# The experts' last product with its operands exchanged: tokens by channels instead of channels by tokens

## The chip, the cores and the metric

The kernel runs on one core of one Trainium2 chip. The metric is device time in microseconds, the median of the runs shown. A core has five engines with a queue each: PE (matrix products into PSUM), DVE (vector), ACT (activations), POOL (general) and SP, which here issues the DMAs. They meet only at semaphores.

## The reference

One transformer layer on x of 8 batches, 512 tokens and 128 channels in float32: 16-head causal attention whose weights are a sparsemax instead of a softmax, then a mixture of 8 experts with the best 2 per token, and one shared expert. Each half ends in a residual sum and a layer norm. What the change concerns is the experts' part:

```python
def _swiglu(x, w1, w2, w3):
    return jax.nn.silu(x @ w1) * (x @ w3) @ w2
# out[token] = shared swiglu + sum over the 2 chosen experts of gate * swiglu_e
x = _layernorm(x + attention(x))
x = _layernorm(x + out_of_experts(x))
```

The kernel computes all 8 experts for all tokens and multiplies by gates that are zero where an expert was not chosen.

## The kernel before

The program works on four things at once. In stage s of the loop in `schedule` (line 199) it makes the scores and the thresholds tau of batch s+1 (names in the code: c), the attention of batch s (b), the residual, the norm and the choice of experts of batch s-1 (f), and the experts of batch s-2 (o); it also projects batch s+2 (p). `schedule` writes one list of items by hand, each engine takes from it the items it has a function for, and works them in that order. A small planner (`Order`) keeps a model of when PE and DVE would be done, from the costs in its tables, and places score products (`scores`) between the other items with `fill`, when a score bank should be free. There are 8 batches, so the stages 2 to 6 have all parts that matter here; stage 7 has no further scores and runs the experts of batch 6 between the attention items of batch 7, in a fixed order; stages 8 and 9 hold what is left of batches 6 and 7.

The experts of a batch are 18 tiles: 9 experts (the shared one and 8) for each of two halves of 256 tokens. For tile j, `up` on PE makes two products of 256 columns, ACT makes silu and a copy, POOL (DVE for the last two batches) multiplies the two into `hid`, with channels of the hidden layer on partitions and tokens along the row, and POOL multiplies by the gate. Two tiles later `down` on PE adds the tile into one PSUM bank, `o_ps`. In a middle stage that bank is `t_ps[1]`, the second of two banks that attention uses for its transposed scores; for the last two batches it is `s_ps[2]`. `down` has the weights `wd` as its stationary operand and `hid` as the moving one, so the sum stands as channels by tokens.

The norm wants tokens on partitions. So `copy_out` on ACT copies the bank to `o_t`, `turn_out` on PE transposes it in four pieces into the bank `work`, and `sum_out` on DVE adds the residual `x1` and takes the statistics for the norm; POOL makes the deviation of them and `scale_out` on ACT scales, and SP stores. `copy_out` stands right ahead of attention in the list, `turn_out` after its second item and `sum_out` after its fourth, except in stage 7, where all three stand ahead.

In attention, `transposed` makes 40 products per batch alternately into `t_ps[0]` and `t_ps[1]`. Its second item (n == 1) waits until `copy_out` has read `t_ps[1]`. ACT applies the threshold with a Relu into `p_t`, POOL masks what lies on the diagonal (`mask`, line 647), and `times_v` multiplies by v into `y_ps`. After the last one, ACT copies `y_ps`, `project_y` (line 806) multiplies by the output weights, and SP is let go to load the stacks `q_st` and `k_st` for the batch two further on (`load_stacks`, lines 540 and 542). DVE finds the largest eight of each part of a score row (line 1003), and after the last score it sorts them (`thresholds`, from line 1023) to find tau.

## Time and profile before

| what | us |
|---|---|
| time, median of 3 runs | 934.33 (933.47 to 934.68) |
| span of the profiled execution, first to last instruction | 932.8 |
| PE busy | 625.2 |
| DVE busy | 641.4 |
| POOL busy | 405.7 |
| ACT busy | 374.5 |

Times in the profile are counted from the first instruction. A matmul's busy time runs from its start until its result is through, so that consecutive matmuls overlap, and their pace is read from one start to the next. A float32 product shows as two loads and two matmuls. "Idle" ahead of an instruction is its engine's, with the instruction or transfer that ended it.

### The profile page before, as it was taken

Reading aid. Unit: us, or ns where it says so; the run is one execution under the profiler, and the core shown is the slowest. Engines: PE = TensorE matmul, PEld = TensorE weight load, DVE = VectorE, ACT = ScalarE, POOL = GpSimd, SP = SyncE. Lnnn points to the kernel's source line nnn. Section 1 sums busy time; section 2 is a strip of 40 time slices with the busy share of each in tenths; the row PEclk is TensorE's granted clock in tenths of the full one; section 3 lists DMA queues with packets and bytes.
Section 4 is the critical chain, followed back from the end, with each engine's and each line's share of the span. In section 5 each row is a group of like instructions: output and inputs, shape, how many; then the busy total and the mean of one; then the engine's idle time right before and its main releaser. Section 6 shows DMA issues by size and latency. Waiting matters only on the chain. (4 is left out here: it accounts for less than half of the span.)

```text
span 932.8 us, 12827 instructions
## 1 busy us (share of the span) xinstructions
PE 625.2 (67%) x3780; PEld 359.7 (39%) x3781; DVE 641.4 (69%) x2613; ACT 374.5 (40%) x817; POOL 405.7 (43%) x555
## 2 busy tenths in 40 slices
PE   3067129804987398758976897689761987779575
PEld 1033014301534164336444643454440634547264
DVE  6049967984699478966896689768965789632132
ACT  2020005601563157424742475247520563366543
POOL 4010012501247363675348435943490625954323
PEclk9999999955699799998979899989895999989968
DMA  5112000111031000410041004100310011020020
GB/s 152 76 57 80 34 3 24 35 72 44 12 119 75 35 15 24 155 73 15 24 148 79 15 24 142 80 19 14 144 80 3 15 46 57 2 104 12 1 103 11
DMA packets 30204, 51.82 MB, mean 56 GB/s; under 512 B 4272, under 2 KB 26928, under 8 KB 26928
## 3 DMA queue, kind: packets, MB, share of 16 engines
q1 hardware_dynamic: 30128, 50.94, 15.5%
q8 instruction: 31, 0.51, 0.2%
q14 instruction: 45, 0.37, 0.1%
HBM read 42.02 MB, written 8.52 MB: 54 GB/s over the span
## 5 line engine op out<-in xcount | busy, mean ns | idle before, releaser
L1003 DVE MAX8 top<-s_ps 128x8 f32<-128x64 f32 (+4 forms) x1920 | 312.4, 235 | 147.5 <-PE s_ps L738 145.9
L736 PE MATMUL s_ps<-k_st,q_st 72*128 72x128 bf16 (+3 forms) x512 | 156.3, 347 | 96.6 <-DMA k_st<-k_parts 80.3
L919 ACT ACTIVATE p_t<-t_ps 128x512 f32<-128x512 f32 x320 | 181.1, 596 | 83.6 <-PE t_ps L784 79.0
L647 POOL TENSOR_SCALAR_AFFINE_SELECT p_t<-p_t 128x512 f32<-128x512 f32 x128 | 98.6, 784 | 145.3 <-ACT p_t L919 140.2
L784 PE MATMUL t_ps<-q_st,k_st 75*128 75x384 bf16 (+3 forms) x512 | 122.6, 314 | 13.3 <-ACT p_t L919 10.5
L690 POOL TENSOR_TENSOR hid<-hid,gate 128x256 f32<-128x256 f32 x128 | 108.1, 845 | 43.7 <-DVE hid L1184 23.5
L736 PEld LDWEIGHTS s_ps<-k_st,q_st 72*128 72x128 bf16 x512 | 53.6, 106 | 189.6 <-DMA k_st<-k_parts 82.7
L676 POOL TENSOR_TENSOR hid<-silu,lin 128x256 f32<-128x256 f32 x108 | 103.6, 960 | 50.3 <-ACT lin L947 50.0
L738 PE MATMUL s_ps<-mask_q,ident 128*128 128x128 bf16 x512 | 116.8, 245 | 0.0
L797 PE MATMUL y_ps<-p_t,v_pad 128*32 128x512 f32 (+3 forms) x1024 | 95.9, 476 | 17.9 <-POOL p_t L647 17.9
L854 PE MATMUL t_ps<-hid,wd 128*128 128x256 f32 x216 | 73.0, 421 | 41.9 <-POOL hid L690 40.7
L903 ACT COPY tau_t<-misc 64x128 f32<-64x128 f32 x8 | 2.1, 259 | 176.8 <-PE misc L769 176.8
L784 PEld LDWEIGHTS t_ps<-q_st,k_st 75*128 75x128 bf16 x512 | 44.1, 102 | 55.3 <-ACT p_t L919 35.2
L615 POOL TENSOR_TENSOR tau_rest<-tau_t,tau_parts 64x128 f32<-64x128 f32 x8 | 3.4, 422 | 139.5 <-ACT tau_parts L905 139.5
L854 PEld LDWEIGHTS t_ps<-hid,wd 128*128 128x128 f32 x216 | 37.3, 196 | 66.9 <-POOL hid L690 61.1
L738 PEld LDWEIGHTS s_ps<-mask_q,ident 128*128 128x128 bf16 x512 | 56.1, 109 | 10.8 <-issue 4.7
L604 POOL TENSOR_TENSOR rest<-rest,parts 128x512 f32<-128x512 f32 x16 | 18.5, 1156 | 76.2 <-ACT parts L885 76.2
L946 ACT ACTIVATE silu<-work 128x256 f32<-128x256 f32 x54 | 20.7, 384 | 75.5 <-PE work L846 44.4
L797 PEld LDWEIGHTS y_ps<-p_t,v_pad 128*32 128x32 f32 x1024 | 25.1, 114 | 60.8 <-issue 38.9
L1184 DVE TENSOR_TENSOR hid<-silu,lin 128x256 f32<-128x256 f32 x36 | 16.1, 446 | 46.3 <-ACT lin L947 44.8
L946 ACT ACTIVATE silu<-t_ps 128x256 f32<-128x256 f32 x54 | 20.8, 384 | 64.3 <-POOL hid L690 35.1
L1021 DVE TENSOR_TENSOR m_b<-m_a 128x1024 f32<-128x1024 f32 (+1 forms) x32 | 39.3, 1230 | 0.0
(149 smaller groups left out, 1028.4 us busy)
## 6 DMA issues: line engine op xcount, KB each, us to landing
gate<-gates_t SPq DMA_DIRECT2D x16, 1024.0 KB, 5.8
q_st<-q_parts SPq DMA_DIRECT2D x24, 384.0 KB
k_st<-k_parts SPq DMA_DIRECT2D x8, 1152.0 KB
q_parts<-parts SPq DMA_DIRECT2D x24, 128.0 KB, 6.6
k_parts<-parts SPq DMA_DIRECT2D x24, 128.0 KB, 6.6
x_in<-in_L_attn_x SPq DMA_DIRECT2D x8, 256.0 KB, 2.7
x_res<-in_L_attn_x SPq DMA_DIRECT2D x8, 256.0 KB, 2.8
out<-f_summed SPq DMA_DIRECT2D x8, 256.0 KB, 2.2
```

The costliest lines, as they stand in the source:

```text
L647: last = nc.gpsimd.affine_select(out=on_diagonal, in_=on_diagonal, compare_op=ALU.is_ge, fill=0.0, base=0, pattern=[[0, 4], [1, P]], chann ...
L676: product = nc.gpsimd.tensor_tensor(h[:], silu[j % 2][:], lin[j % 2][:], ALU.mult)
L690: nc.gpsimd.tensor_tensor(h3, h3, gate[half][:, :, k - 1, :], ALU.mult).then_inc(hid_ready, 1)
L736: nc.tensor.matmul(bank[:, 0:w], q_st[p][0:KROWS, h * T + qt * P:h * T + qt * P + P], k_st[p][0:KROWS, h * T:h * T + w], start=True, stop= ...
L738: nc.tensor.matmul(bank[:, w - P:w], ident16[:], mask_q[:, T - P:T], start=False, stop=True).then_inc(s_ready, 1)
L784: last = nc.tensor.matmul(bank[:, col:col + w], k_st[p][0:KTAU, h * T + kt * P:h * T + kt * P + P], q_st[p][0:KTAU, h * T + kt * P:h * T + ...
L797: last = nc.tensor.matmul(y_ps[32 * j:32 * j + 32, kt * P:T], v_pad[:, kt, 4 * j + g, :], p_t[blk][:, j, at:at + w], start=(g == 0 and blk ...
L854: nc.tensor.matmul(o_ps[:, half * HALF:(half + 1) * HALF], wd[:, k, :], hid[j % (LAG + 1)][:], start=k == 0, stop=k == NJ - 1).then_inc(do ...
L919: nc.scalar.activation(dst, src, ACT.Relu).then_inc(p_ready, 1)
L946: nc.scalar.activation(silu[j % 2][:], bank[:, 0:HALF], ACT.Silu).then_inc(up_act, 1)
L1003: last = nc.vector.max(top[:, r, k, :], s_ps[(b.n * ROWSETS + r) % SBANKS][:, k:w:count])
L1021: link(nc.vector.tensor_tensor(d[:, :, 1, :], s[:, :, 0, :], s[:, :, 1, :], ALU.min))
```

## The change

`down` exchanges its operands. The tile of `hid`, in two pieces of 128 tokens, is now the stationary operand, and `wd` of 128 columns the moving one; the result is tokens by channels, each piece of 128 tokens in a quarter of the same bank. One of the 36 products of a batch clears the bank's accumulation, the first. `copy_out`, `turn_out`, their buffer `o_t` and their two semaphores go. `sum_out` reads the bank of the sum itself, and stands in the list where `copy_out` stood, in all stages. What waited for the copy (the second transposed product, and the first `down` of the next batch) waits for the read by `sum_out` instead. The planner loses the cost of `turn_out`; it charges DVE's 2.2 us for `sum_out` at the new place.

```diff
--- before.py
+++ after.py
@@ -72,7 +72,7 @@
 
 
 
-    PE = dict(up=0.85, down=0.43, transposed=0.22, turn_out=0.9, turn_x1=0.9, logits=1.7, project_x=0.9,
+    PE = dict(up=0.85, down=0.43, transposed=0.22, turn_x1=0.9, logits=1.7, project_x=0.9,
               project_qk=0.85, project_v=1.7, project_y=1.7, turn_gates=0.2, count_short=0.1, turn_tau=0.2)
     DVE = dict(sort=22.5, residual=2.2, sum_out=2.2, flags=1.2, route=0.1, fix=1.3)
     SCORES_PE, SCORES_DVE = 0.054, 0.13
@@ -226,13 +226,11 @@
             order.scores()
         order.fill()
 
-        add("copy_out", o)
+        add("sum_out", o)
         chosen, projected = choose(f), project(p)
         order.before_sort = chosen
         if s == B - 1:
 
-            add("turn_out", o)
-            add("sum_out", o)
             expert = experts(f)
             for _ in range(12):
                 next(chosen, None)
@@ -245,11 +243,7 @@
         else:
             for n, _ in enumerate(attention(b)):
                 order.fill()
-                if n == 1:
-                    add("turn_out", o)
-                elif n == 3:
-                    add("sum_out", o)
-                elif n == 12:
+                if n == 12:
                     add("scale_out", o)
                 if n > 6 and n % 5 == 0:
                     next(projected, None)
@@ -370,7 +364,6 @@
         silu = [sb(f"silu{i}", [P, HALF]) for i in range(2)]
         lin = [sb(f"lin{i}", [P, HALF]) for i in range(2)]
         hid = [sb(f"hid{i}", [P, HALF]) for i in range(LAG + 1)]
-        o_t = sb("o_t", [P, T])
         f_summed = sb("f_summed", [P, QT, C])
         f_stats = sb("f_stats", [P, QT, 6])
         f_moments = sb("f_moments", [P, QT, 2])
@@ -442,8 +435,6 @@
         product_ready = sem("product_ready")
         hid_ready = sem("hid_ready")
         down_done = sem("down_done")
-        o_copied = sem("o_copied")
-        o_turned = sem("o_turned")
         o_read = sem("o_read")
         f_norm_step = sem("f_norm_step")
         f_var_shifted = sem("f_var_shifted")
@@ -773,7 +764,7 @@
                 if n == 0:
                     pe.wait_ge(tau_rows, 48 * b.n + 48)
                 if n == 1 and b.n > 1:
-                    pe.wait_ge(o_copied, b.n - 1)
+                    pe.wait_ge(o_read, b.n - 1)
 
                 if b.n or n > 1:
                     pe.wait_ge(p_ready, JOBS * b.n + n - 1)
@@ -849,22 +840,18 @@
                 half, k = j // NJ, j % NJ
                 pe.wait_ge(hid_ready, TILES * b.n + j + 1)
                 if j == 0:
-                    pe.wait_ge(o_copied, b.n)
+                    pe.wait_ge(o_read, b.n)
                 *_, o_ps = banks_of_experts(b)
-                nc.tensor.matmul(o_ps[:, half * HALF:(half + 1) * HALF], wd[:, k, :], hid[j % (LAG + 1)][:],
-                                 start=k == 0, stop=k == NJ - 1).then_inc(down_done, 1)
-
-            def turn_out(b):
-                pe.wait_ge(o_copied, b.n + 1)
-                pe.wait_ge(o_read, b.n)
-                for t in range(QT):
-                    last = nc.tensor.transpose(work[:, t * P:(t + 1) * P], o_t[:, t * P:(t + 1) * P], ident[:])
-                last.then_inc(o_turned, 1)
+                for i in range(2):
+                    t = 2 * half + i
+                    last = nc.tensor.matmul(o_ps[:, t * P:(t + 1) * P], hid[j % (LAG + 1)][:, i * P:(i + 1) * P],
+                                            wd[:, k, :], start=j == 0 and i == 0, stop=j == TILES - 1 and i == 1)
+                last.then_inc(down_done, 1)
 
             each(pe, dict(project_x=project_x, project_qk=project_qk, project_v=project_v, scores=scores,
                           count_short=count_short, fix=fix, turn_tau=turn_tau, transposed=transposed,
                           times_v=times_v, project_y=project_y, turn_x1=turn_x1, logits=logits,
-                          turn_gates=turn_gates, up=up, down=down, turn_out=turn_out))
+                          turn_gates=turn_gates, up=up, down=down))
 
         @block.scalar
         def _(act):
@@ -962,17 +949,10 @@
                 act.wait_ge(f_rstd_ready, b.n + 1)
                 normalise(f_summed, f_summed, f_minus_mean, f_rstd, result_ready)
 
-            def copy_out(b):
-                *_, o_ps = banks_of_experts(b)
-                act.wait_ge(down_done, TILES * b.n + TILES)
-                act.wait_ge(o_turned, b.n)
-                nc.scalar.copy(o_t[:], o_ps[:]).then_inc(o_copied, 1)
-
             each(act, dict(project_x=project_x, project_qk=project_qk, project_v=project_v,
                            second_parts=second_parts, turn_tau=turn_tau, transposed=transposed,
                            scale_x1=scale_x1, scale_out=scale_out, copy_y=copy_y, turn_x1=turn_x1,
-                           softmax=softmax, turn_gates=turn_gates, up=up,
-                           copy_out=copy_out))
+                           softmax=softmax, turn_gates=turn_gates, up=up))
 
         @block.vector
         def _(dve):
@@ -1169,9 +1149,10 @@
                 ins.then_inc(route_step, 1)
 
             def sum_out(b):
-                dve.wait_ge(o_turned, b.n + 1)
+                *_, o_ps = banks_of_experts(b)
+                dve.wait_ge(down_done, TILES * b.n + TILES)
                 dve.wait_ge(sent, 16 * b.n)
-                nc.vector.tensor_tensor(f_summed[:], work[:].rearrange("p (t c) -> p t c", c=C), x1[b.n % 3][:],
+                nc.vector.tensor_tensor(f_summed[:], o_ps[:].rearrange("p (t c) -> p t c", c=C), x1[b.n % 3][:],
                                         ALU.add).then_inc(o_read, 1)
                 dve.wait_ge(o_read, b.n + 1)
                 normalise_moments(chain(f_norm_step, b, NORM), f_summed, f_stats, f_moments)
```

## Rows read from the trace of the kernel before

**Rows 1.** The page's first part: engine, busy us, share of the span, instructions.
```profile
PE 625.2 (67%) x3780; PEld 359.7 (39%) x3781; DVE 641.4 (69%) x2613; ACT 374.5 (40%) x817; POOL 405.7 (43%) x555
```

**Rows 2.** Windows: a whole middle stage; then line 854 (`down`) alone, batch 6.
```profile
379.40:474.67 95.27, 71.42 (x475) 42.06 (x471) 75.31 (x310) 46.52 (x103) 55.90 (x69) 0.95 0.19 65
...
834.00:866.00 32.00, 10.97 (x36) 6.59 (x36) 1.00 0.13 50
```

**Rows 3.** Timeline of SP and PE: start, us, instruction, [idle before <-releaser].
```profile
385.32 2.25 SPq L540 DMA_DIRECT2D q_st<-q_parts  x3
387.61 0.69 SPq L542 DMA_DIRECT2D k_st<-k_parts  x1
...
417.99 0.29 PE L736 MATMUL s_ps<-k_st,q_st 72*128 72x128 bf16 x1 [6.02 <-DMA k_st<-k_parts]
```

**Rows 4.** The chain of waits at the program's end: start, us, what.
```profile
884.72 0.48 ACT o_t L969
...
904.75 0.43 PE s_ps L854 x2
...
922.29 0.71 PE s_ps L854 x2
...
923.02 0.59 ACT o_t L969
...
923.66 0.71 PE work L861 x4
...
924.40 0.70 DVE f_summed L1174
```

**Rows 5.** Timelines of PE and its loads, windows cut inside runs of matmuls.
```profile
877.78 0.71 PE L806 MATMUL misc<-wp_sb,y_sb 128*128 128x128 f32 x4 [0.70 <-ACT y_sb L924]
...
878.22 0.72 PE L806 MATMUL misc<-wp_sb,y_sb 128*128 128x128 f32 x5
...
920.99 0.30 PEld L854 LDWEIGHTS s_ps<-hid,wd 128*128 128x128 f32 x2 [0.68 <-POOL hid L690]
```

**Rows 6.** Timeline of PE at two seams.
```profile
819.54 0.70 PE L854 MATMUL t_ps<-hid,wd 128*128 128x256 f32 x2 [0.79 <-POOL hid L690]
820.91 0.66 PE L861 MATMUL work<-ident,o_t 128*128 128x128 f32 x4 [0.68 <-ACT o_t L969]
821.41 0.60 PE L816 MATMUL misc<-ident,x 128*128 128x128 f32 x4
...
886.15 1.06 PE L816 MATMUL misc<-ident,x 128*128 128x128 f32 x4
```

**Rows 7.** Window with PE's granted clock (the number after the busy times).
```profile
883.20:900.30 17.10, 9.65 (x31) 7.99 (x32) 6.40 (x30) 8.77 (x19) 1.70 (x4) 0.50 0.22 80
```

**Rows 8.** Timeline of DVE at the start of attention (stage 2) and at its end.
```profile
340.38 0.63 DVE L1003 MAX8 top<-s_ps 128x8 f32<-128x64 f32 x4 [0.21 <-PE s_ps L738]
341.50 3.06 DVE L1003 MAX8 top<-s_ps 128x8 f32<-128x96 f32 x19 [0.49 <-PE s_ps L738]
344.47 0.67 DVE L1174 TENSOR_TENSOR f_summed<-work,x 128x512 f32<-128x512 f32 x1
...
346.08 0.38 DVE L1113 BATCH_NORM_AGGREGATE f_moments<-f_stats 128x2 f32<-128x6 f32 x4
...
378.26 1.23 DVE L1025 TENSOR_TENSOR m_a<-top 128x1024 f32<-128x1024 f32 x1
```

**Rows 9.** Timeline of PE at the start of attention (stage 2).
```profile
340.85 0.39 PE L784 MATMUL t_ps<-q_st,k_st 75*128 75x512 bf16 x1 [0.29 <-ACT o_t L969]
...
341.57 0.60 PE L861 MATMUL work<-ident,o_t 128*128 128x128 f32 x4
342.01 0.38 PE L784 MATMUL t_ps<-q_st,k_st 75*128 75x512 bf16 x1
...
346.33 1.07 PE L797 MATMUL y_ps<-p_t,v_pad 128*32 128x512 f32 x8
```

**Rows 10.** Timeline of POOL at the end of attention (stage 2).
```profile
376.59 0.64 POOL L647 TENSOR_SCALAR_AFFINE_SELECT p_t<-p_t 128x512 f32<-128x512 f32 x1
379.53 4.73 POOL L647 TENSOR_SCALAR_AFFINE_SELECT p_t<-p_t 128x512 f32<-128x512 f32 x3 [2.30 <-ACT p_t L919]
```

## The prediction, made before the changed kernel ran

> **What bounds the kernel now.** I read the page first: no engine is busy the whole time, PE two thirds of the span [rows 1]. In the windows, a middle stage of the loop over batches lasts 95 us with PE busy 71 and DVE 75 of them [rows 2]. So I looked for the wait that ends last in a stage. At its start PE stands 6.02 us until 417.99 for the k_st load of the next batch, and SP issued that group of loads from 385.32 on [rows 3], when the attention's last product into y_ps let it. Nothing that runs between those two times is on the path. The path of a middle stage is: end of attention, these loads, the flags and tau, the last seven expert tiles, attention again. The copy and the transposes sit at the seam between the expert tiles and attention. In the end of the program there are no scores of a next batch; there the chain of waits itself goes through them [rows 4].
>
> **The down product.** A float32 product shows on PE as two loads and two matmuls. A warm tile of `down` with 256 columns starts its follower 0.43 us later [rows 4]. The new form, stationary and moving both 128 by 128 in float32, is not in `down` but is what project_y (L806) already does: five matmuls in 0.72 us, the last 0.28 long, so (0.72 - 0.28) / 4 = 0.11 us each [rows 5]. Four make 0.44 to 0.45, so 0.015 us more per tile. A tile that stands alone takes 0.71 (four of L806 from idle) against 0.71 now [rows 4, 5]: nothing. It counts where PE sets the pace: 18 tiles in the 32 us of 834 to 866 (36 matmuls) [rows 2], 18 in the last batch, and the last seven tiles of each of five middle stages: 18 x 0.015 = 0.27, again 0.27, and 35 x 0.015 = 0.53 us. In the sort stretch it costs nothing, for that lies under the k_st load, and ahead of batch 7's attention `down` waits for POOL (0.79 us idle [rows 6]); without these covers the other 73 of the 144 tiles would cost 1.1 us.
>
> Here a rule speaks against the change. In the Trainium skill, TensorE: Matmul & The Clock Gate, section "The mechanism", it says of loads: "overlaps with in-flight MATMULs **only when row_grp differs**". All loads here take all rows, so by that the two added loads per tile would stand open. The trace disagrees: L806 issues a load and a matmul each 0.11 us.
>
> **The end of the program, three seams.** Last batch: the last `down` ends at 923.00, the copy and four transposes follow, the sum starts at 924.40 [rows 4]. The sum now reads the bank after a wait like the copy's (0.02 us), so it starts near 923.05: gain 1.35, less the 0.27 above. The seam before (sum of batch 6): the normalised x1 of batch 7 is complete at 884.72, but turn_x1 starts at 886.15, behind copy and transposes [rows 4, 6]. It could start 0.05 after x1: gain 1.38. The sum of batch 6 (2 us on DVE) falls into DVE's idle time after the residual's moments, and POOL's part of it queues behind the one that x1 needs. The stage of batch 7's attention: the last `down` starts at 819.54 and turn_x1 at 821.41, with 0.68 us of wait for the copy between [rows 6]; PE could go on 0.45 after 819.54: gain 821.41 - 819.99 = 1.42. The attention there is queued behind it, so it moves as well. Less 0.27: 1.15. The three together: -1.08 - 1.38 - 1.15 = -3.61.
>
> An unknown in these: from 883.2 to 900.3 the granted clock is 0.50 (1.2 GHz) and full only then [rows 7]; PE had stood from 878.94 [rows 5] until the copy's end. If the work moves 1.4 us ahead and the rise does not, up to 1.4 us of work runs at half speed: loss 0 to 0.7 at each of two places. I take 0, since both stretches also wait for gates by DMA.
>
> **The seams of the five middle stages.** The diff removes here 0.59 us of ACT and four transposes of PE, and moves the 2 us of sum_out (0.67 sum, then the statistics to 346.46 [rows 8]) ahead of attention. It also adds a wait. The second transposed product writes the bank that `down` summed in; it waited for the copy and started at 340.85, after 0.29 us of idle [rows 9]. Now it waits for DVE. DVE is then in a score tile from 340.38 to 341.01 [rows 8], so the sum runs from 341.05 to 341.72 and the product starts near 341.78: 0.93 later. Queued behind it on PE are the next score products, so DVE gets nothing new; but it has the statistics to do until 343.04 and does not starve. The transposes (341.57 to 342.01 [rows 9]) are gone: the third product starts 0.93 - 0.44 = 0.49 late.
>
> Whether that 0.49 reaches the end of attention is not shown by any row. From above: the whole 0.93, if PE would have done the transposes in idle time anyway. From below: -0.44, if the wait is absorbed and only the removed PE work shows. DVE is ahead for its part: its idle 0.49 before 341.50 [rows 8] is filled by the sum, and the rest of its work is the same. The planner, which now charges the 2.2 us before the first products instead of after the fourth, puts fewer score products between them. I take 0 per stage, between the ends, because a later score product waits for DVE, which is ahead by as much as PE is behind. POOL's part of the sum moves ahead of the first mask; the product with v that needs the mask runs at 346.33 [rows 9], 3.3 us after the statistics would end.
>
> **Sum.** Ends -3.61, tiles of the middle +0.53, seams 0: -3.08 us. The profiled execution spans 932.8, which is 1.5 below the median of 934.33; the differences are taken inside it and carried to the median: 931.2 us. What a measurement can tell from no change is about 0.2%, 1.9 us: below 932.5 is faster, above 936.2 slower.
>
> **The rivals.**
> 1. The forecast: the gains are those of the ends. Each seam -0.35 to +0.35, clock included: 929.4 to 933.0. Chance 0.50, of which 0.08 above 932.5.
> 2. The removed work shows in the middle as well: 5 x -0.44 = -2.2, so 929.0. For it: PE's 71 of 95 us. Against it: the added wait. 0.18.
> 3. The wait at the second product shows whole: 5 x 0.93 = 4.65, so 934.33 - 3.08 + 4.65 = 935.9, the same as before. For it: the old wait for the copy is in the trace. Against it: PE has 0.44 less to do. 0.17.
> 4. Slower: the late attention meets the early sort. POOL's mask takes 0.64 us while DVE does scores and 4.73 / 3 = 1.58 in the sort; the last fast one runs 376.59 to 377.23, the sort starts at 378.26 [rows 8, 10]. If attention comes 0.49 late and the sort 0.49 early, that mask loses its margin of 1.03 to within 0.05. From there it costs 0.94 on top of 0.49: 5 x 1.43 = 7.15, so 938.4. It decides only if both shifts come whole: 0.11. In the Trainium skill, SBUF — State Buffer, section "Who interferes with whom", a DVE instruction with two SBUF inputs contends with a GpSimd instruction that reads SBUF; the masks' two durations agree, and the sum with one input in PSUM is no such instruction.
> 5. The added loads stand open. Two loads from idle take 0.30 us together [rows 5], so an open one costs up to 0.15; two per tile on the 71 tiles of PE's pace are 21.3 us, less the 1.1 already counted: 951.4. Against it: L806's pace. 0.04. By the rule named above this would be the result.
>
> **How the numbers follow.** Faster: 0.42 of the first and 0.18 of the second, 0.60. Same: 0.08 and 0.17, 0.25. Slower: 0.11 and 0.04, 0.15. The time is that of the first, 931.2. The range goes from below the second, with both ends of its seams, 928.0, to above the third, 936.5; it leaves out the fourth and fifth and a little below, 0.2 in all.
>
> **What would show it.** In the new profile: `down` as four matmuls of 128 columns with 0.44 to 0.45 us from the first to what follows; the last sum 0.05 after the last `down`; turn_x1 of batch 7 right after x1 and not 1.4 later; in the middle stages the second transposed product waiting for DVE's sum, about 0.9 idle, and the third about 0.5 late; from the second product to the last y_ps product of a stage the same length within 0.5. The prediction is wrong if the stages from one k_st load to the next change by more than 0.5 us each, in either direction, if the masks ahead of the sort become slow, or if PE's pace in the expert tiles changes by more than 0.05 us a tile.

## The result, and the profile after

The changed kernel takes 950.68 us (median of 5, 944.21 to 953.6) against 934.33 (933.47 to 938.07, 5 runs on the same chip): 1.0153 times as long, with a 95% interval of 1.0107 to 1.0198. It is slower by 16.3 us, outside the range of 928.0 to 936.5. A ratio compares the runs that were not disturbed, so here and below it can differ from that of two medians. The profiled execution of it is its fastest, 944.21 us with a span of 942.2.

The page's first part of the changed kernel, against [rows 1]: the copy and the transposes are gone, and PE is busy for 15 us more than before, not less.

```profile
PE 640.3 (68%) x4036; PEld 381.9 (41%) x4037; DVE 648.1 (69%) x2613; ACT 370.3 (39%) x809; POOL 413.1 (44%) x555
```

More matmuls explain little of that: `down` is 576 of 0.275 us for 288 of 0.379, and consecutive ones overlap. So the stages are to be set side by side. A stage is taken here from the end of one copy of y_ps to the end of the next (ACT), in us:

| stage | 2 | 3 | 4 | 5 | 6 | 7 | from there to the end |
|---|---|---|---|---|---|---|---|
| before | 103.1 | 95.9 | 94.8 | 93.1 | 108.1 | 100.4 | 55.1 |
| after | 103.1 | 95.5 | 96.5 | 95.3 | 114.9 | 105.2 | 52.9 |

Stages 0 and 1 have no sum, so the change isn't in them; they came out 3.6 us apart in these two executions (282.5 and 278.9). From stage 2 on it is 650.3 against 663.3 us: 13.0 lost, 2.2 of gain at the end of the program included. The loss is in the middle, where the forecast took 0 per stage: 10.3 in stages 2 to 6, and 4.8 in stage 7.

Inside those stages it is attention that grows. These windows run from its first to its last transposed product, stages 2 to 6. A row gives the window and its length, then busy us (and instructions) of PE, its loads, DVE, ACT and POOL, then PE's granted clock, which is the number to read, the DMA share and GB/s. First the kernel before, stages 2 and 6 (3 to 5 are 40.2, 40.2 and 40.1 us at 1.00):

```profile
340.20:380.30 40.10, 35.97 (x295) 17.12 (x293) 35.29 (x207) 29.79 (x56) 17.16 (x26) 1.00 0.16 57
...
736.40:773.40 37.00, 32.80 (x279) 15.02 (x277) 31.97 (x201) 25.59 (x48) 13.13 (x23) 1.00 0.17 66
```

Then the changed kernel:

```profile
337.50:378.40 40.90, 36.52 (x291) 17.26 (x288) 33.10 (x204) 29.20 (x55) 17.43 (x26) 0.96 0.20 68
431.00:474.70 43.70, 40.17 (x296) 20.10 (x295) 33.21 (x212) 29.67 (x55) 15.50 (x23) 0.85 0.15 46
525.20:571.20 46.00, 41.95 (x296) 20.76 (x295) 33.42 (x212) 29.79 (x55) 15.49 (x23) 0.81 0.16 52
620.30:666.50 46.20, 42.10 (x296) 20.87 (x294) 33.45 (x212) 29.78 (x55) 15.49 (x23) 0.82 0.15 45
737.40:781.30 43.90, 39.57 (x269) 17.89 (x267) 30.24 (x191) 25.15 (x47) 11.08 (x19) 0.77 0.15 55
```

In stages 3 to 5 the same 295 or so matmuls take 40 to 42 us of PE instead of 36, and the five attentions 220.7 us instead of 197.6. Before, the clock was full through all of them. After, in stages 3 to 6, it is at half (0.50, which is 1.2 GHz of 2.4) for a stretch at the head of attention; stages 3 and 5:

```profile
430.30:444.00 13.70, 12.32 (x53) 6.58 (x54) 7.52 (x47) 5.55 (x10) 4.10 (x8) 0.50 0.00 1
...
621.40:638.50 17.10, 16.38 (x80) 8.78 (x81) 8.20 (x49) 8.62 (x15) 4.20 (x8) 0.50 0.01 1
```

PE is busy for 12.32 of 13.70 and 16.38 of 17.10 us there: it has become the engine that is busy nearly all the time, and DVE, busy for 35.29 of 40.10 us before, is busy about half the time. What PE did ahead of it is in its timeline, first the end of the expert tiles and the head of attention of stage 3, then of stage 4:

```profile
429.82 0.28 PE L727 MATMUL s_ps<-k_st,q_st 72*128 72x256 bf16 x1 [0.46 <-DVE top L983]
...
430.61 0.50 PE L727 MATMUL s_ps<-k_st,q_st 72*128 72x384 bf16 x1 [0.45 <-DVE top L983]
...
431.01 0.63 PE L775 MATMUL t_ps<-q_st,k_st 75*128 75x512 bf16 x1
432.71 0.61 PE L775 MATMUL t_ps<-q_st,k_st 75*128 75x512 bf16 x1 [1.06 <-DVE f_summed L1155]
...
525.16 0.38 PE L775 MATMUL t_ps<-q_st,k_st 75*128 75x512 bf16 x1
527.03 0.61 PE L775 MATMUL t_ps<-q_st,k_st 75*128 75x512 bf16 x1 [1.49 <-DVE f_summed L1155]
```

A transposed product of 512 columns takes 0.38 us at full clock and 0.61 to 0.63 at half, so a row tells its clock. Two things stand out, both new. The second transposed product waits for the sum, as the forecast said: 1.09, 1.06, 1.49, 1.49 and 1.30 us in stages 2 to 6 (0.29 before [rows 9]). And there is a second kind of idle ahead of attention in stages 3 to 6, 0.46 and 0.45 us, where score products wait for DVE (0.22, 0.37 and 0.45 in stages 4 to 6). The planner's new order has 13 scores among the last 5 or 4 expert tiles there, where 16 stood among 7, and DVE can't read them as fast. In stage 3 the clock is already at half when the added wait begins. In stage 6 the first transposed product already takes 0.57 us, so there too the fall comes ahead of the wait. So two suspects: the wait, and the planner's new order.

The order also did something good, in the part between attentions. Rows of PE of stage 3, against [rows 3]:

```profile
413.92 0.22 PE L727 MATMUL s_ps<-k_st,q_st 72*128 72x128 bf16 x1
...
418.27 0.42 PE L760 MATMUL misc<-ident,neg_tau 128*64 128x128 f32 x1 [3.90 <-DVE neg_tau L1086]
```

The first score starts with no wait for k_st, where it had 6.02; 13 or 14 tiles' `down` (11 before) now run ahead of tau, and 5 or 4 (7 before) between tau and attention. So the parts between the attentions are shorter, and 23.1 us more in the five attentions became only 10.3 in stages 2 to 6. The clock of the whole stage, against [rows 2], is 0.88 for 0.95:

```profile
379.80:476.00 96.20, 77.27 (x503) 48.38 (x503) 74.38 (x308) 46.17 (x101) 55.07 (x70) 0.88 0.16 55
```

The seams at the end of the program went as forecast. The last `down` on PE and the last sum on DVE, against [rows 4]:

```profile
929.68 0.61 PE L847 MATMUL s_ps<-wd,hid 128*128 128x128 f32 x4
930.12 0.60 PE L836 MATMUL s_ps<-x_t,wu 128*128 128x256 f32 x2
...
933.15 0.71 PE L847 MATMUL s_ps<-wd,hid 128*128 128x128 f32 x4 [0.60 <-POOL hid L681]
```

```profile
933.90 0.69 DVE L1155 TENSOR_TENSOR f_summed<-s_ps,x 128x512 f32<-128x512 f32 x1 [1.60 <-PE s_ps L847]
```

`down` starts its follower after 0.44 us, a tile alone takes 0.71, and the sum starts 0.04 after the last one ends.

### The profile page after: what moved, and what is told of

Same layout as the page of the kernel before. It is cut to its first block, busy times and chain, and to the rows that moved or that the text cites. A ratio compares the mean times of both kernels' runs of the same rounds, so it can differ in the third digit from the quotient of the medians.

```text
span 942.2 us, 13315 instructions
## 1 busy us (share of the span) xinstructions
PE 640.3 (68%) x4036; PEld 381.9 (41%) x4037; DVE 648.1 (69%) x2613; ACT 370.3 (39%) x809; POOL 413.1 (44%) x555
## 4 chain that ended last, share of the span: by engine, by line
PE 38%; DVE 19%; POOL 17%; DMA 10%; issue 8%; ACT 6%; SPq 1%; DVEq 1%; another core or an unknown queue 1%; POOLq 0%; ACTq 0%
DVE top L983 11%; DMA k_st<-k_parts 10%; POOL hid L667 7%; PE y_ps L788 7%; PE t_ps L775 7%; POOL hid L681 7%; PE s_ps L727 6%; ACT p_t L906 3%; PE t_ps L847 2%; POOL p_t L638 2%; PE s_ps L729 2%; PE work L706 2%; PE s_ps L836 2%; PE s_ps L847 2%; PE s_ps L837 2%
## 5 line engine op out<-in xcount | busy, mean ns | idle before, releaser
L727 PE MATMUL s_ps<-k_st,q_st 72*128 72x128 bf16 (+3 forms) x512 | 162.3, 355 | 77.4 <-DMA k_st<-k_parts 59.5
L638 POOL TENSOR_SCALAR_AFFINE_SELECT p_t<-p_t 128x512 f32<-128x512 f32 x128 | 86.2, 688 | 175.4 <-ACT p_t L906 170.6
L775 PE MATMUL t_ps<-q_st,k_st 75*128 75x384 bf16 (+3 forms) x512 | 133.7, 338 | 16.9 <-ACT p_t L906 8.6
L681 POOL TENSOR_TENSOR hid<-hid,gate 128x256 f32<-128x256 f32 x128 | 119.1, 931 | 48.7 <-DVE hid L1165 24.2
L667 POOL TENSOR_TENSOR hid<-silu,lin 128x256 f32<-128x256 f32 x108 | 112.6, 1044 | 41.8 <-ACT lin L934 41.0
L729 PE MATMUL s_ps<-mask_q,ident 128*128 128x128 bf16 x512 | 120.2, 249 | 0.0
L847 PE MATMUL t_ps<-wd,hid 128*128 128x128 f32 x432 | 76.7, 303 | 60.2 <-POOL hid L681 58.2
L788 PE MATMUL y_ps<-p_t,v_pad 128*32 128x512 f32 (+3 forms) x1024 | 99.9, 491 | 7.9 <-POOL p_t L638 7.9
L847 PEld LDWEIGHTS t_ps<-wd,hid 128*128 128x128 f32 x432 | 62.7, 201 | 87.7 <-POOL hid L681 80.9
L775 PEld LDWEIGHTS t_ps<-q_st,k_st 75*128 75x128 bf16 x512 | 47.4, 109 | 56.5 <-ACT p_t L906 30.6
L933 ACT ACTIVATE silu<-work 128x256 f32<-128x256 f32 x54 | 20.7, 383 | 76.0 <-POOL hid L681 43.5
L788 PEld LDWEIGHTS y_ps<-p_t,v_pad 128*32 128x32 f32 x1024 | 25.0, 115 | 53.3 <-issue 36.5
```

The lines of the kernel that those rows point to most:

```text
L638: last = nc.gpsimd.affine_select(out=on_diagonal, in_=on_diagonal, compare_op=ALU.is_ge, fill=0.0, base=0, pattern=[[0, 4], [1, P]], chann ...
L667: product = nc.gpsimd.tensor_tensor(h[:], silu[j % 2][:], lin[j % 2][:], ALU.mult)
L681: nc.gpsimd.tensor_tensor(h3, h3, gate[half][:, :, k - 1, :], ALU.mult).then_inc(hid_ready, 1)
L727: nc.tensor.matmul(bank[:, 0:w], q_st[p][0:KROWS, h * T + qt * P:h * T + qt * P + P], k_st[p][0:KROWS, h * T:h * T + w], start=True, stop= ...
L729: nc.tensor.matmul(bank[:, w - P:w], ident16[:], mask_q[:, T - P:T], start=False, stop=True).then_inc(s_ready, 1)
L775: last = nc.tensor.matmul(bank[:, col:col + w], k_st[p][0:KTAU, h * T + kt * P:h * T + kt * P + P], q_st[p][0:KTAU, h * T + kt * P:h * T + ...
```

## The experiments

Suspects: the added wait for DVE's sum; the planner's order, which changed with its charges; the added loads of `down`; and, once the clock was seen, PE's granted clock as that through which the first two act (D in the expectations). Each kernel ran 5 to 12 times beside the kernel before on the same chip; below, the first two characters stand for its name. The table gives median, ratio with its interval, and length and granted clock of the five attentions (stages 2 to 6) from windows like those above, of each kernel's profiled execution.

| kernel | us | ratio | attention, us | granted clock |
|---|---|---|---|---|
| before | 934.33 | | 40.1 40.2 40.2 40.1 37.0 | 1.00 in all |
| changed | 950.68 | 1.0153 [1.0107, 1.0198] | 40.9 43.7 46.0 46.2 43.9 | .96 .85 .81 .82 .77 |
| e1_old_places | 966.42 | 1.0319 [1.0301, 1.0338] | 45.2 46.9 47.0 45.2 43.5 | .89 .85 .82 .89 .84 |
| e2_old_work_new_places | 941.8 | 1.0033 [1.0011, 1.0056] | 39.8 44.2 44.3 39.0 42.5 | .96 .83 .82 1.00 .77 |
| e3_copy_kept | 932.55 | 0.9948 [0.9932, 0.9963] | 40.1 40.1 40.2 40.1 37.0 | 1.00 in all |
| e4_sum_charged_late | 955.12 | 1.0178 [1.0163, 1.0194] | 45.9 46.1 45.3 47.3 46.1 | .85 .85 .86 .82 .78 |
| f1_busy_in_wait | 940.12 | 1.0044 [1.0016, 1.0073] | 41.2 41.2 41.2 41.2 38.2 | 1.00 in all |
| f2_changed_busy_in_wait | 926.12 | 0.9877 [0.9839, 0.9916] | 39.5 41.1 40.0 40.0 40.0 | 1.00 .96 1.00 1.00 .92 |
| f3_sum_in_free_bank | 930.62 | 0.9933 [0.9908, 0.9958] | 39.6 39.7 39.7 39.7 36.5 | 1.00 in all |
| f4_wait_alone | 953.77 | 1.0112 [1.0047, 1.0176] | 41.2 41.2 41.1 41.2 48.9 | 1.00 1.00 1.00 1.00 .72 |
| g1_free_bank_new_places | 940.91 | 1.0035 [1.0011, 1.0059] | 40.2 44.8 44.7 43.7 42.6 | .96 .81 .82 .84 .77 |
| g2_free_bank_new_places_busy | 927.5 | 0.99 [0.9866, 0.9933] | 39.6 41.1 39.7 39.7 40.1 | 1.00 .96 1.00 1.00 .91 |

The kernel before had medians of 936.84, 936.25 and 936.69 beside the groups e, f and g.

**The work changed, the order as before.** The planner is charged as in the kernel before, so scores and tiles stand where they stood; the work, the sum's place and the wait are those of the change.

```diff
-        add("sum_out", o)
+        if o:
+            order.items.append(("sum_out", o))
...
+                if o and n == 1:
+                    order.pe += 0.9
+                elif o and n == 3:
+                    order.dve += order.DVE["sum_out"]
```

> The changed kernel, with every score product and expert tile at the place it had in the kernel before (in each middle stage 16 scores among the last expert tiles, 12, 14, 15 and 5 in the four quarters of attention; 11 tiles ahead of the flags): the planner charges the two old costs at their old places, while the sum itself stays ahead of attention. Theory A (the loss is the planner's new order): the time returns to what the prediction had for the operations alone, 929 to 934. Theory B (the loss is the second transposed product, which now waits for DVE's sum): the wait is still there, so 945 to 953. Theory C (the loss is down with twice the loads): it is still there too, so 945 to 953.

966.42 us: worse than the change itself by more than 15, so the new order is not the whole cause, and in sum it helped. It is also above every range that I had written down. PE at the head of attention, stage 2, then DVE:

```profile
340.34 0.39 PE L783 MATMUL t_ps<-q_st,k_st 75*128 75x512 bf16 x1 [1.09 <-DVE f_summed L1163]
...
342.46 0.39 PE L735 MATMUL s_ps<-k_st,q_st 72*128 72x256 bf16 x1 [0.89 <-DVE top L991]
342.75 0.63 PE L783 MATMUL t_ps<-q_st,k_st 75*128 75x512 bf16 x1
```

```profile
339.62 0.67 DVE L1163 TENSOR_TENSOR f_summed<-t_ps,x 128x512 f32<-128x512 f32 x1
...
341.64 3.06 DVE L991 MAX8 top<-s_ps 128x8 f32<-128x96 f32 x19
```

```profile
342.30:352.60 10.30, 10.14 (x48) 5.92 (x49) 5.29 (x33) 3.50 (x7) 3.11 (x5) 0.50 0.00 0
```

DVE does not stand here: behind the sum it does the statistics (340.32 to 341.61) and reads no scores meanwhile. So PE stands twice, 1.09 us for the sum and 0.89 for score banks that DVE has not yet read, and at 342.3 the clock goes to half for 10.3 us with PE busy for 10.14 of them. The second idle comes with the sum's new place on DVE; in the run below that keeps the copy and the sum's old place, it is 0.24. In stages 3, 5 and 6 the clock also falls only after both, in stage 4 right after the first.

**The work as before, the order of the change.** Copy, transposes and sum stand ahead of attention, and the planner is charged as in the changed kernel (the transposes at 0). The diff is against the kernel before.

```diff
         add("copy_out", o)
+        add("turn_out", o)
+        add("sum_out", o)
...
-                if n == 1:
-                    add("turn_out", o)
-                elif n == 3:
-                    add("sum_out", o)
-                elif n == 12:
+                if n == 12:
```

> The kernel before, operations untouched (copy, transposes, old down), but its items in the changed kernel's order: copy_out, turn_out and sum_out together ahead of attention, with 8 or 9 scores instead of 12 in attention's first quarter, 10 to 18 instead of 5 to 10 in its last, and 12 to 14 tiles instead of 10 or 11 ahead of the flags. Theory A: as slow as the changed kernel or some us slower, 945 to 957. Theories B and C: 933 to 937, since neither DVE's sum holds a bank nor down has changed.

941.8 us, 1.0033 times before. That lies between the two ranges I had, 933 to 937 and 945 to 957. The clock falls in stages 2, 3, 4 and 6 with no wait for the sum at the second product. Windows of stages 3 and 5:

```profile
434.10:478.30 44.20, 41.64 (x295) 20.83 (x294) 32.48 (x205) 29.68 (x55) 15.44 (x23) 0.83 0.14 52
...
623.20:662.20 39.00, 35.47 (x296) 17.36 (x295) 33.03 (x210) 29.37 (x55) 15.44 (x23) 1.00 0.15 54
```

In stages 3, 4 and 6 the fall comes at the score products that wait for DVE (0.45 us each time), ahead of the transposes and of DVE's sum, so the order suffices for a fall. Where none came, in stage 5, the attention took 39.0 us.

**The copy kept, the transposes gone.** `down` is the new one, ACT copies the bank as before, and the sum reads the copy at its old place: no added wait, old order.

```diff
-                nc.vector.tensor_tensor(f_summed[:], o_ps[:].rearrange("p (t c) -> p t c", c=C), x1[b.n % 3][:],
+                nc.vector.tensor_tensor(f_summed[:], o_t[:].rearrange("p (t c) -> p t c", c=C), x1[b.n % 3][:],
```

> The new down, but ACT still copies the sum out of its bank, and DVE's sum reads the copy at its old place after the fourth product of attention; only the transposes are gone. Scores and tiles stand at the places of the kernel before. It has no wait for DVE at the second transposed product. Theory A: 930 to 934. Theory B: 930 to 934 as well, so against e1 it shows what that wait costs by itself: up to 5 us. Theory C: 945 to 953.

932.55 us, faster than before by 0.52%. The attentions are as before, with the clock full:

```profile
339.10:379.20 40.10, 35.68 (x291) 16.66 (x288) 35.30 (x207) 29.87 (x56) 17.14 (x26) 1.00 0.16 50
```

So `down` with twice the loads costs nothing that shows. The transposes are gone too, and attention is no shorter for it. The second transposed product still waits for the copy; it starts 0.67 us after the first (339.06), as before:

```profile
339.73 0.39 PE L783 MATMUL t_ps<-q_st,k_st 75*128 75x512 bf16 x1 [0.29 <-ACT o_t L964]
```

**DVE charged late, PE's charge dropped.** As the first, but without the 0.9 for PE at n == 1.

```diff
+                if o and n == 3:
+                    order.dve += order.DVE["sum_out"]
```

> The changed kernel, where the planner charges the sum's 2.2 us of DVE at the old place (after the fourth product) and only leaves out the 0.9 us of the transposes on PE. In the order this gives 11 scores in attention's first quarter, 7 to 14 in its last, and 11 to 13 tiles ahead of the flags: between the two orders. Theory A: between the two times, 935 to 945. Theories B and C: 945 to 953.

955.12 us, the clock low in all five attentions (0.78 to 0.86). It is above the ranges I had for it, lies between the change and the first experiment and tells the two charges apart no further: each of the three orders tried with the wait loses the clock.

**Work for PE in the wait.** The first experiment, with six products of constants into the unused bank `work` ahead of the wait, in stages 2 to 6. They add work whose result nobody reads.

```diff
+                if n == 1 and 1 < b.n < B - 1:
+                    pe.wait_ge(up_act, 2 * TILES * (b.n - 1))
+                    for _ in range(6):
+                        nc.tensor.matmul(work[:], ident16[:], mask_q[:, 0:T], start=True, stop=True)
                 if n == 1 and b.n > 1:
                     pe.wait_ge(o_read, b.n - 1)
```

> e1_old_places with one thing added: ahead of the second transposed product of the five middle stages PE makes six products of constants into a free bank, 1.3 us of work without use, so that it does not stand still for its 1.09 us of wait for DVE's sum. The wait itself stays. e1 ran attention of every middle stage 10 to 17 us at half the granted clock. Theory D (the idle makes PE's clock fall, and the slow clock is the loss): clock 1.0 in the middle attentions again, 930 to 940. Theory B (the wait delays what stands behind it, and that is the loss): 960 to 970 as e1.

940.12 us for 966.42: 26 us back for six useless products a stage. This is the run that names the clock, for neither the wait nor the order nor any transfer changed. The trace shows five of the six products. PE, stage 2, and two windows (the second is the stretch that was at 0.50 in the first experiment):

```profile
338.38 0.38 PE L787 MATMUL t_ps<-q_st,k_st 75*128 75x512 bf16 x1
338.82 1.24 PE L777 MATMUL work<-mask_q,ident 128*128 128x512 bf16 x5
339.90 0.38 PE L787 MATMUL t_ps<-q_st,k_st 75*128 75x512 bf16 x1
...
341.97 0.28 PE L735 MATMUL s_ps<-k_st,q_st 72*128 72x256 bf16 x1 [0.85 <-DVE top L995]
```

```profile
338.40:379.60 41.20, 36.70 (x296) 17.40 (x295) 35.30 (x207) 29.40 (x55) 17.21 (x26) 1.00 0.15 49
...
342.00:352.00 10.00, 9.66 (x82) 5.24 (x82) 7.60 (x50) 7.36 (x13) 3.59 (x6) 1.00 0.07 20
```

The second product starts 1.52 after the first, as late as without the filling (1.47), and the second idle of 0.85 is there too; but the clock stays, and in the 10 us that follow PE does 82 matmuls for 48. What is left, 41.2 for 40.1 us, is what the wait and the sum's earlier place cost by themselves: 1.1 a stage.

**The same in the changed kernel.** Its six products stand ahead of the wait in the new order.

```diff
+                if n == 1 and 1 < b.n < B - 1:
+                    pe.wait_ge(up_act, 2 * TILES * (b.n - 1))
+                    for _ in range(6):
+                        nc.tensor.matmul(work[:], ident16[:], mask_q[:, 0:T], start=True, stop=True)
                 if n == 1 and b.n > 1:
```

> The changed kernel with its own order and the same six products of constants in the wait at the second transposed product (there 1.06 to 1.49 us). Theory D: most of the loss goes, 932 to 943; what is left over 934 is the new order's. Theory B: 944 to 954 as the changed kernel.

926.12 us, 0.9877 times before: the change plus useless work is the fastest of all kernels here, below the range of 932 to 943. Stage 4's attention, which took 46.0 in the change:

```profile
523.30:563.30 40.00, 36.61 (x301) 17.85 (x301) 33.49 (x212) 29.51 (x55) 15.44 (x23) 1.00 0.19 59
```

With the clock held the new order is the better one: stages 4 and 5 take 89.1 us each from copy to copy, for 94.8 and 93.1 before. The gain lies between the attentions, and part of it may be clock again: from the end of stage 4's attention to the head of stage 5's (563.3 to 612.3) it is 49.0 us at a granted clock of 1.00, where the kernel before took 53.3 (570.4 to 623.7) at 0.90. No run separates the filled wait for k_st from that.

**No wait: the sum in a bank that attention doesn't use.** `work` is free once nothing is transposed into it, so the middle stages sum there; the sum stands at its old place, the order is the old one.

```diff
-            return work, t_ps[0], t_ps[1]
+            return t_ps[0], t_ps[1], work
...
-                if n == 1 and b.n > 1:
-                    pe.wait_ge(o_read, b.n - 1)
```

> The new down sums in the bank called work, and up uses the two attention banks, so the second transposed product has nothing to wait for; DVE's sum reads the bank directly, at its old place after the fourth product, and everything else has the places of the kernel before. Neither copy nor transposes. Theories B and D: the prediction's gain at the end and no cold attention, 927 to 932, at or below the variant that keeps the copy (932.55).

930.62 us, 0.9933 times before, with no useless work:

```profile
338.10:377.70 39.60, 35.65 (x291) 16.68 (x289) 35.26 (x207) 29.24 (x55) 17.11 (x26) 1.00 0.13 47
```

Each attention is 0.4 to 0.5 us shorter than before, 2.4 in all, and after the last copy of y_ps 52.3 us follow for 55.1. The shorter attention is the wait for the copy, which is gone, and not the transposes, which the run with the copy kept lacks as well: the second product now follows the first at once, some 0.22 us later where it was 0.67.

```profile
338.07 0.60 PE L778 MATMUL t_ps<-q_st,k_st 75*128 75x512 bf16 x2
```

**The wait alone, in the kernel before.** DVE fills 768 columns of a buffer that it overwrites later, at the place of the new sum, and the second transposed product waits for that. The fill is extra work; nothing else changes.

```diff
+            def hold(b):
+                dve.wait_ge(down_done, TILES * b.n + TILES)
+                nc.vector.memset(m_a[:, 0:768], 0.0).then_inc(held, 1)
...
+                        pe.wait_ge(held, b.n - 1)
```

> The kernel before, with old down, copy, transposes and order, and one thing added in the five middle stages: DVE fills 768 columns of a spare buffer (about 0.7 us) where the changed kernel has its sum, and the second transposed product waits for that. Theory D: PE's idle there grows from 0.29 to about 1.0 us, the clock falls in attention, 945 to 970. If the wait costs only its length: 934 to 938, DVE's 5 x 0.7 included.

Median 953.77, between 940.2 and 955.16, ratio 1.0112 with a wide interval. Stages 2 and 6 of the profiled execution, and PE in stage 6:

```profile
337.50:378.70 41.20, 36.00 (x296) 17.18 (x293) 35.98 (x209) 29.79 (x56) 17.20 (x26) 1.00 0.18 56
...
739.80:788.70 48.90, 44.24 (x284) 20.41 (x281) 34.04 (x206) 26.20 (x48) 13.19 (x23) 0.72 0.13 50
```

```profile
741.55 0.59 PE L789 MATMUL t_ps<-q_st,k_st 75*128 75x512 bf16 x1 [1.35 <-issue]
```

The same idle of 1.35 us in all five stages let the clock fall in one of them only. So this wait, alone, brings PE to the edge: where the clock holds it costs 1.1 us a stage, as in the filled kernel, and where it falls 12 (48.9 for 37.0). From these two prices I estimate 941.8 us with no fall and 952.6 with one; five of the six times lie within 3 us of these, and only one of them has a trace. The fill here is 0.7 us and has no statistics behind it, and there is no second idle of 0.89: the next is 0.20. In the first experiment, which has both, the clock fell in all five.

**The free bank in the order of the change**, without the wait, then with six products of constants, into y_ps, whose result nobody reads either.

```diff
-            return work, t_ps[0], t_ps[1]
+            return t_ps[0], t_ps[1], work
...
-                if n == 1 and b.n > 1:
-                    pe.wait_ge(o_read, b.n - 1)
```

The second has besides:

```diff
+                if n == 1 and 1 < b.n < B - 1:
+                    pe.wait_ge(y_copied, b.n)
+                    for _ in range(6):
+                        nc.tensor.matmul(y_ps[:], ident16[:], mask_q[:, 0:T], start=True, stop=True)
```

> The changed kernel in its own order, but down sums in the bank called work (as in f3_sum_in_free_bank), so nothing waits for DVE's sum at the second transposed product. Against f3 it differs in the order alone. If the new order is the better one when PE's clock holds (f2_changed_busy_in_wait: 926.12 with a filled wait of some 1.1 us in five stages): 919 to 924. If the new order makes the clock fall by itself, as in the profile of e2_old_work_new_places (13 to 19 us at half the clock in three middle attentions): 928 to 945. If the order is worth nothing and f2's gain is the fill alone: 929 to 932.

> g1 with six products of constants (1.3 us) at the second transposed product of the five middle stages, into the bank y_ps, which is free there; PE has no wait there to fill, so they stand on its path. If the clock holds in g1: 5 us slower than g1, 925 to 929. If it falls in g1: faster than g1, 922 to 928.

940.91 without and 927.5 with the filling. Without it, the clock falls at 432.8, with no wait for the sum anywhere; PE and the window of stage 3:

```profile
431.94 0.28 PE L727 MATMUL s_ps<-k_st,q_st 72*128 72x256 bf16 x1 [0.46 <-DVE top L980]
...
432.73 0.50 PE L727 MATMUL s_ps<-k_st,q_st 72*128 72x384 bf16 x1 [0.45 <-DVE top L980]
```

```profile
432.80:449.80 17.00, 17.00 (x83) 8.99 (x84) 9.52 (x58) 9.11 (x16) 4.30 (x9) 0.50 0.05 16
```

PE is busy for all 17.00 us at half clock. In stages 3, 4 and 6 it is at half before DVE's sum begins (434.10 in stage 3), so here the sum's place on DVE is not the trigger either. With the filling, the clock is back soon in stage 3 and held in stages 4 and 5 (1.00):

```profile
430.50:471.60 41.10, 37.72 (x301) 18.33 (x301) 33.34 (x212) 29.46 (x55) 15.53 (x23) 0.96 0.19 57
```

The Trainium skill has a like case: TensorE: Matmul & The Clock Gate, section "A second HAM failure mode: psum-queue depth-cycling", tells of a kernel in which PE idled for a little between groups of matmuls, often enough for the clock to swing between its levels. The traces here agree: idles of 0.2 to 1.5 us, one or a few close together, go before the falls at the head of these attentions.

## Why the prediction was wrong

The step that failed is "The seams of the five middle stages", with its "I take 0 per stage". The wait was placed right: forecast about 0.9 us of idle behind DVE's sum, measured 1.06 to 1.49. Three things about it were not.

- *It is not absorbed.* I argued that DVE is ahead by as much as PE is behind. But DVE goes on with the sum's statistics, and PE waits for it a second time (0.85 to 0.89 in the old order). With the clock held, the wait shows whole: attention 41.2 us in the filled kernel against 39.7 in the free bank, both in the old order, and 41.2 against 40.1 before. That is 5.4 us over the five stages, near the 4.65 of rival 3. The other end came out in number, 2.4 us for the 2.2 of rival 2, but not by its cause: with the transposes gone and the copy kept, attention was no shorter (e3), so the 2.4 are the wait for the copy (f3), which rival 2 did not price.
- *Idle of PE costs clock.* I weighed the granted clock at two seams of the end, where a row had 0.50, and not in attention, where all rows had 1.00. I did not ask what it would cost to lose that full clock, beyond the 0.35 us of a seam's range, "clock included". The runs show that it was near to falling: 1.35 us of idle a stage, added alone, took it away in one of five. No rival had the mechanism; rival 5 came out at 951.4, next to the measured 950.68, by luck: its cause is refuted.
- *The planner.* I said that it "puts fewer score products between" the first transposed products, and did not ask what else moves. Two or three tiles moved ahead of tau, the scores among those that were left came too thick for DVE, and PE idles there in pieces of 0.2 to 0.5 us. This order loses the clock by itself (1.0033 and 1.0035 in the two kernels without the added wait), but once the clock is held in attention it is worth more than the whole forecast: 926.12 against 940.12, both with the wait and the filling.

So the loss in attention has two triggers, either of which can make the clock fall, and one way of acting. Both were taken out, and the clock stayed in all five attentions (e3 and f3); each was left without the other, and it fell (e1 and, once in five, f4; e2 and g1); PE was kept busy, and nearly all came back (f1, f2, g2). How much of the 16.3 us belongs to which trigger can't be split: in stages 3 and 6 the fall comes ahead of the wait, in stages 4 and 5 during it.

Two more things stay open. The first trigger holds the wait and the sum's early place on DVE together, and no run has the early sum in the old order without the wait. And the 4.8 us that stage 7 lost go with the order, not with the wait or the clock in attention: that stage takes 105.2 to 107.3 us in all five kernels of the new order, filled or not, and 100.3 to 101.3 in those of the old one (103.8 in f4). The list leaves 6 score products behind stage 6's last transposed one, where there were none, which may be why (e4, between the orders, leaves 3 and takes 104.7); no run tried it alone.

The other points:

- *The down product*: right. 0.44 us from tile to follower, 0.71 alone. The rule on loads from the Trainium skill (TensorE: Matmul & The Clock Gate, "The mechanism") does not hold for them: by it the added loads would stand open, and the pace is 0.44. Rival 5 with it is refuted by e3, which has all the added loads and is faster than before.
- *The end of the program*: forecast -1.08 and -1.38 for its last two seams, -2.46 together; after the last copy of y_ps, 52.9 us follow for 55.1, -2.2. turn_x1 of batch 7 starts 0.05 after x1, as forecast (ACT, then PE; [rows 6]):

```profile
894.64 1.65 ACT L938 ACTIVATE x<-summed,minus_mean,rstd 128x128 f32<-128x128 f32 x4 [5.33 <-POOL minus_mean L651]
```

```profile
896.34 1.12 PE L807 MATMUL misc<-ident,x 128*128 128x128 f32 x4 [5.82 <-ACT x L938]
```

  The unknown there, a clock that rises no earlier, did not cost: it is low for 13.7 us where it was for 17.1 [rows 7].

```profile
894.50:908.20 13.70, 6.44 (x21) 5.33 (x22) 4.15 (x22) 7.47 (x15) 1.81 (x5) 0.50 0.13 30
```

- *The stage of batch 7's attention*, forecast -1.15: the seam shrank, the stage did not. From the last `down` to turn_x1 it is 1.02 us for 1.87 [rows 6], at half clock:

```profile
830.32 1.22 PE L847 MATMUL t_ps<-wd,hid 128*128 128x128 f32 x4 [1.62 <-POOL hid L681]
831.34 1.06 PE L807 MATMUL misc<-ident,x 128*128 128x128 f32 x4
```

  The stage is 105.2 us for 100.4. Even in f3, with the clock held before it and the old order, it is 100.3. The gain of this term is not there.
- *Rival 4*, a late attention in the early sort: not so. In stage 4, where attention is 46.0 us long, the masks ahead of the sort are fast (0.63, and 1.22 for two), for the sort starts late with it; over the program the masks take 86.2 us where they took 98.6 (POOL, then DVE, against [rows 10]):

```profile
569.88 1.22 POOL L638 TENSOR_SCALAR_AFFINE_SELECT p_t<-p_t 128x512 f32<-128x512 f32 x2 [1.93 <-ACT p_t L906]
571.98 0.63 POOL L638 TENSOR_SCALAR_AFFINE_SELECT p_t<-p_t 128x512 f32<-128x512 f32 x1 [0.87 <-ACT p_t L906]
```

```profile
572.81 1.22 DVE L1005 TENSOR_TENSOR m_a<-top 128x1024 f32<-128x1024 f32 x1
```

- *The sum without the wait*: with no middle wait and the old order (f3) the time is near rival 2, 929.0, which is 5.3 below 934.33; measured 5.6 below its own 936.25. The end's two seams bear that out; the middle agrees by another cause, as said. What failed is the wait that I put at nothing, and the clock behind it.

## What to carry to other kernels

A full clock in the profile is no margin: PE was at 1.00 in the five attentions before, and idles of 0.2 to 1.5 us took it to 0.50. So ask of each added wait and each moved item not only what it delays, but how idle it leaves PE, and price a stretch at half clock as a rival. When a result buffer loses its copy, the wait moves to its reader; a bank freed by the same change may take the result instead (0.9933 here, against 1.0153). An operation that moves ahead on another engine can make the first engine wait twice, for its result and for what that engine does behind it. And a planner's charge that is dropped with an operation reorders everything behind it, so work and order are to be tried apart.

## What the runs showed of the hardware

An idle of 1.35 us of PE, the same in five stages and each time with one of 0.64 us about 1 us before it, let the granted clock stay at 1.00 four times and fall to 0.50 once in the same execution (f4). It fell right after idles of 1.09 and 0.89 (e1, stage 2) and of 0.83, 0.46 and 0.45 (g1, stage 3). Once low there, it stayed for 10 to 17 us although the profile has PE busy for up to all of them (17.00 of 17.00 us). Six products of constants a stage kept it at 1.00 (f1): for the clock they served as well as useful ones. Stage 2 of the changed kernel stayed at 1.00 through its head (337.5 to 345.0) after the same 1.09 us as in e1. Its order has 8 scores among the first ten products there, not 12, and no idle of 0.89 follows, only this one of 0.33:

```profile
340.78 0.39 PE L775 MATMUL t_ps<-q_st,k_st 75*128 75x384 bf16 x2 [0.33 <-ACT p_t L906]
```

Which idle tips the clock stays open.
